# Zero matmuls and earlier transposes in the opening, and three issuing queues for the last tile's packing

### What does this kernel compute?

```python
e = jnp.stack([tbl_0[ids[:, 0]], ..., tbl_25[ids[:, 25]]], axis=1)      # (2048, 26, 128)
all_vecs = jnp.concatenate([r_dense_proj[:, None, :], e], axis=1)       # (2048, 27, 128)
interactions = jnp.einsum('bnd,bmd->bnm', all_vecs, all_vecs)
rows, cols = np.triu_indices(27, k=1)
z = jnp.concatenate([r_dense_proj, interactions[:, rows, cols]], axis=1)
h = jnp.concatenate([z, r_dense_proj], axis=1)                          # (2048, 607)
h = jnp.maximum(h @ W_top1 + b_top1, 0.0)                               # 512
h = jnp.maximum(h @ W_top2 + b_top2, 0.0)                               # 256
y = h @ W_top3                                                          # (2048, 1)
```

### Which lines change?

VectorE writes zeros into one chunk of `packed_lo` as its first instruction, and TensorE runs 19 matmuls on them (10, 4 and 5) around the first spreads of indices. The spreads 2 and 3 go from ahead of the selections to after selection 2 and 5. The four groups of transposes of tile 0 go from after selections 34, 38, 42, 46 to after 22, 26, 30, 36. For the last tile, the twelve packing DMAs are issued by SyncE, GpSimd and ScalarE, four each, where SyncE and GpSimd issued six each.

```diff
+END_BY_SP, END_BY_POOL, END_BY_ACT = (0, 1, 4, 5), (2, 3, 6, 7), (8, 9, 10, 11)
...
-    out = [("ids", 0), ("ids", 1), ("lead", 0, HALF_CHUNKS), ("table_hi", 0, 0), ("table_lo", 0, 0),
-           ("lead", HALF_CHUNKS, THIRDS), ("table_hi", 0, 1), ("table_lo", 0, 1), ("ids", 2), ("ids", 3)]
+    out = [("zeros", 10), ("ids", 0), ("zeros", 4), ("ids", 1), ("lead", 0, HALF_CHUNKS), ("zeros", 5),
+           ("table_hi", 0, 0), ("table_lo", 0, 0), ("lead", HALF_CHUNKS, THIRDS), ("table_hi", 0, 1), ("table_lo", 0, 1)]
...
-    for at, u in ((18, 4), (23, 5), (34, 6), (36, 7), (44, 8), (60, 9)):
+    for at, u in ((2, 2), (5, 3), (18, 4), (23, 5), (34, 6), (36, 7), (44, 8), (60, 9)):
...
-    for at, step in ((34, clump(0, 0)), (38, clump(0, 1)), (42, clump(0, 2)), (46, clump(0, 3))):
+    for at, step in ((22, clump(0, 0)), (26, clump(0, 1)), (30, clump(0, 2)), (36, clump(0, 3))):
...
-                    for n in LAST_BY_SP:
+                    for n in LAST_BY_SP if t == TILES - 2 else END_BY_SP:
...
-                for n in LAST_BY_POOL:
+                for n in LAST_BY_POOL if t == TILES - 2 else END_BY_POOL:
...
+            def work_on_zeros(n):
+                pe.wait_ge(s_zeros, 1)
+                for _ in range(n):
+                    nc.tensor.matmul(bank_m[:, 0:COLS], packed_lo[:, 0, 0:P], packed_lo[:, 0, :], start=True, stop=True)
...
+            def pack_end():
+
+                act.wait_ge(s_g_act, 2 * TILES)
+                act.wait_ge(s_g_dve, 2 * TILES)
+                for n in END_BY_ACT:
+                    pack_part(act, TILES - 1, n).then_inc(s_last_act[PLACED[n][0]], 16)
...
             def last_split(k):
-                for who, done in ((LAST_BY_SP, s_last), (LAST_BY_POOL, s_last_pool)):
+                for who, done in ((LAST_BY_SP + END_BY_SP, s_last), (LAST_BY_POOL + END_BY_POOL, s_last_pool),
+                                  (END_BY_ACT, s_last_act)):
                     count = sum(PLACED[n][0] == k for n in who)
                     if count:
-                        act.wait_ge(done[k], 2 * 16 * count)
+                        act.wait_ge(done[k], 16 * count)
...
+                    if step[1] == 0:
+                        pack_end()
                     last_split(*step[1:])
...
+            nc.vector.memset(packed_lo[:, 0, :].bitcast(f32), 0.0).then_inc(s_zeros, 1)
             dve.wait_ge(s_iota, 2)
```

More of the change, by code:

```diff
@@ L349, in dlrm_tower @@
         s_last = [sem(f"s_last{k}") for k in range(NPAIRCHUNKS)]
+        s_last_act = [sem(f"s_last_act{k}") for k in range(NPAIRCHUNKS)]
         s_last_pool = [sem(f"s_last_pool{k}") for k in range(NPAIRCHUNKS)]
@@ L353, in dlrm_tower @@
         s_rows2 = sem("s_rows2")
+        s_zeros = sem("s_zeros")
         s_out = sem("s_out")
@@ L648, in _ @@
             for step in PLAN:
-                if step[0] == "ids":
+                if step[0] == "zeros":
+                    work_on_zeros(*step[1:])
+                elif step[0] == "ids":
                     spread_ids(*step[1:])
```

### Where does the old version spend its time?

One profiled execution on the slowest core, in us unless ns is written; L12 is line 12 of the kernel. 1 busy time (PEld: TensorE's weight loads), 2 busy tenths in 40 slices (PEclk: granted clock), 3 DMA queues, 4 the chain that ended last, 5 costly groups with the idle time before them and its releaser, 6 DMA issues.

```text
span 364.4 us, 13979 instructions
## 1 busy us (share of the span) xinstructions
PE 342.6 (94%) x6164; PEld 307.6 (84%) x6164; DVE 221.5 (61%) x452; ACT 197.9 (54%) x339; POOL 264.8 (73%) x276
## 2 busy tenths in 40 slices
PE   3979999999999999999999999999999999998886
PEld 2869888988889998899999998899888998796675
DVE  5898987855753667357656666466554676334142
ACT  4567845657736366455555366354654466465431
POOL 6777777777777777777777777777777777777430
PEclk9999999999999999999999999999999999999999
DMA  7979426433523333332343333243343333322110
GB/s 183 228 190 240 150 72 164 120 84 75 154 69 98 84 111 100 94 91 80 99 114 100 81 113 99 72 112 88 95 112 102 71 83 98 74 73 58 38 23 1
DMA packets 23104, 37.29 MB, mean 102 GB/s; under 512 B 6657, under 2 KB 14725, under 8 KB 23044
## 3 DMA queue, kind: packets, MB, share of 16 engines
q0 software_dynamic: 8576, 16.89, 18.6%
q1 hardware_dynamic: 11012, 11.64, 13.0%
q10 hardware_dynamic: 3456, 7.87, 6.8%
HBM read 33.27 MB, written 0.01 MB: 91 GB/s over the span
## 4 chain that ended last, share of the span: by engine, by line
PE 81%; DVE 8%; issue 3%; DMA 3%; POOL 3%; ACT 1%; SPq 1%; ACTq 0%; DVEq 0%
PE bank_s L534 42%; PE bank_g L582 13%; PE bank_m L601 7%; PE bank_t L564 7%; PE bank_m L644 5%; DVE onehot L821 4%; PE bank_m L590 3%; POOL gathered L503 3%; DVE lo L802 2%; DMA vecs<-products 1%; DMA products<-in_tbl 1%; PE bank_s L644 1%; PE bank_s L601 1%; PE bank_g L551 1%; DMA gathered<-in_tbl,ids_all 1%
## 5 line engine op out<-in xcount | busy, mean ns | idle before, releaser
L503 POOL DMA_INDIRECT gathered<-in_tbl,ids_all x256 | 257.0, 1004 | 79.2 <-issue 76.8
L534 PE MATMUL bank_s<-onehot,hi 125*128 125x256 f32 x656 | 173.8, 302 | 5.3 <-DVE onehot L821 3.0
L821 DVE TENSOR_SCALAR onehot<-spread,row 125x768 fp32r<-125x768 int32 (+2 forms) x262 | 135.0, 551 | 56.1 <-PE bank_s L534 50.7
L534 PE MATMUL bank_s<-onehot,lo 125*128 125x256 f32 x656 | 162.3, 282 | 0.0
L534 PEld LDWEIGHTS bank_s<-onehot,hi 125*128 125x128 f32 x656 | 124.4, 190 | 14.4 <-DVE onehot L821 6.8
L534 PEld LDWEIGHTS bank_s<-onehot,lo 125*128 125x128 f32 x656 | 125.0, 191 | 0.3
L669 ACT ACTIVATE vecs<-bank_t 128x512 f32<-128x512 f32 x64 | 78.0, 1218 | 49.1 <-PE bank_t L564 44.5
L832 DVE COPY products<-bank_g 26x416 f32<-26x416 f32 x64 | 37.7, 589 | 44.7 <-PE bank_g L582 44.1
L582 PEld LDWEIGHTS bank_g<-vecs 128*26 128x26 f32 x4096 | 44.6, 103 | 19.4 <-issue 16.8
L582 PE MATMUL bank_g<-vecs 128*26 128x26 f32 x4096 | 55.3, 191 | 3.8 <-issue 3.0
L669 ACT ACTIVATE vecs<-bank_s 128x256 f32<-128x256 f32 (+1 forms) x112 | 48.7, 605 | 11.7 <-PE bank_s L534 11.4
(11 more groups left out here) (67 smaller groups left out, 199.0 us busy)
## 6 DMA issues: line engine op xcount, KB each, us to landing
spread<-in_ids_select ACTq DMA_DIRECT2D x18, 384.0 KB
gathered<-in_tbl,ids_all POOLq DMA_INDIRECT x256
products<-in_tbl SPq DMA_DIRECT2D x8, 448.0 KB
dense<-in_dense_t SPq DMA_DIRECT2D x8, 128.0 KB, 3.8
packed<-products SPq DMA_DIRECT2D x14, 64.0 KB
products<-in_w_pairs SPq DMA_DIRECT2D x1, 768.0 KB, 6.1
spread<-in_ids_select ACTq DMA_DIRECT2D x6, 128.0 KB
packed<-products SPq DMA_DIRECT2D x42, 4.5 KB
```

The costliest lines, as they stand in the source:

```text
L503: pool.indirect_dma_start(out=gathered[:, t % 2, SLOT_OF_GROUP[g] + j, :], out_offset=None, in_=tables[f - 1][:, :], in_offset=bass.Indire ...
L534: last = nc.tensor.matmul(dst[:, at:at + COLS], part[0:SEL_P, c * D:(c + 1) * D], onehot[0:SEL_P, slot, column + j * pitch:column + j * pi ...
L821: nc.vector.tensor_scalar(onehot[0:SEL_P, slot, column:column + n * pitch].rearrange("p (k b) -> p k b", k=n)[:, :, 0:COLS], ids_of(u, SEL_P),
```

### How fast was the old version?

| | us |
|---|---|
| measured, median of 3 (lowest, highest) | 368.51 (367.96, 369.44) |
| the profiled execution, its own time | 366.26 |
| its span | 364.4 |
| TensorE matmul busy | 342.6 (94%) |
| GpSimd busy | 264.8 (73%) |
| VectorE busy | 221.5 (61%) |
| ScalarE busy | 197.9 (54%) |
| the 256 gathers on GpSimd, busy | 257.0, mean 1004 ns of one |
| TensorE matmul busy in 10 to 15, 15 to 20, 20 to 25, 25 to 30 us | 4.23, 5.00, 4.00, 3.85 |
| VectorE busy in the same four stretches | 4.87, 4.17, 4.96, 4.18 |
| TensorE idle before the last gathered group's transposes (at 339.84 us), released by the gather's DMA | 0.99 |

### What was predicted before the run?

The prediction took GpSimd's gathers to hold the end, with TensorE's opening savings mostly handed back before the last gather: 368.5 - 0.9 (GpSimd's waits) - 0.2 (tail) = 367.4 us, range 365.3 to 368.9 us.

### What happened to the run time?

The kernel now needs 0.67% more time.

| | before | after |
|---|---|---|
| median of 26 executions each (lowest, highest) | 368.94 us (366.42, 376.32) | 372.65 us (368.37, 377.11) |
| ratio after to before, 95% interval | | 1.0067 (1.0040 to 1.0095) |
| the profiled execution, its own time; its span | 366.26; 364.4 | 372.71; 370.8 |
| first pair products of tile 0 start | 54.28 us | 56.62 us |
| last table selection matmul starts | 323.95 us | 330.32 us |

The change makes the kernel slower, by 0.67%. Ratios compare executions on the same chip and leave out those over 1.5% above the fastest of their kernel, while medians are of all executions: these lie 1.0% apart. The profiled execution of before was 2.7 us faster than its median, that of after was at its median: of the 6.4 us between the two traces, 3.7 us are between the medians.

A forecast was written before the change was run, and what follows sets the result against it.

The forecast's parts named there:

- With the zeros the clock is up at the first selection.: Opening, TensorE: fast spacing from the first selection saves 1.3 us, the first selection starts up to 1.5 us sooner; 1.2 kept.
- The zeros as work in idle time, at no cost: Opening, TensorE: the sum has no cost for the zero matmuls, only savings, 2.7 us earlier at 60 us.
- The two spreads that moved: Opening, TensorE: spreads 2 and 3 placed between selections; the forecast's sum has no term for them.
- Earlier transposes, 1.5 us: Opening, TensorE: three of four transpose groups, about 0.5 us each, move into waits for VectorE, 1.5 us saved.
- Gathers hold the end, so the opening hardly matters.: End: TensorE idles 0.99 us for the last gather; only GpSimd's 0.9 us of waits can go, so 0.9 us gained.
- The tail, 0.2 us gained: Last tile's packing: chunk 0's wait of 3.95 us counts, ScalarE issues its four while otherwise idle; 0.2 us gained.
- The way to the slower side that the prediction named: Tail: ScalarE's transfers make chunk 0 land later or its issuing delays the split, some 2 us, giving 370.5 us; slower 0.07.

### Why was the prediction wrong?

It forecast 367.4 us, a small gain; the time is 372.65 us against 368.94 us, 0.67% slower by the ratio (0.40 to 0.95%). Main cause: the new opening. With the old opening put back into the changed kernel, and all else left, it took 368.68 us, ratio 1.0002 (0.9973 to 1.0032). The step that failed is the one that had the zero matmuls cost nothing, in idle time, and the clock up at the first selection, and that left the moved spreads out of the sum. In the trace tile 0's first products start at 56.62 us and not at 54.28 us, 2.3 us or 0.6% late, and TensorE, which sets the end, is never less than that behind from there to the last gathered transposes. That this lag alone makes the 0.67% is argued from its size. The lag in the two traces grows by another 4 us before the last selection, and the trace with the old opening back gains 3.5 us of lag in the same stretch, so that growth is not shown to be the change's. Point by point:

- **"With the zeros the clock is up at the first selection." Wrong.** The fast spacing came at 16.2 us, before the change at 11.3 us. The row of selections at half clock grew from 14 to 30 matmuls, at 0.09 us each 1.5 us (part of that is the execution's luck: the old opening measured again had its rise at 13.4 us). Matmuls on zeros do raise the clock: with an unbroken row of 36 the fast spacing was there at 4.9 us. In the change they come as 10, 4 and 5 with spreads and waits between, and then two more spreads stand among the first selections. In the four traces with zeros in this form the rise was at 12.9 to 16.2 us, in the three without any at 11.3 to 14.6 us: they did not bring it forward. With the two spreads back ahead of the selections it was at 12.9 us. The Trainium skill, page "TensorE: Matmul & The Clock Gate", section "What's actually happening", has it that "the default state is throttled, and activity releases the throttle". The rise at 4.9 us and the fall at 11.7 us behind a stretch of waits agree.
- **The zeros as work in idle time, at no cost: wrong.** The first ten put the first spread of indices from 3.40 to 3.62 us, and the four ahead of the second put that from 4.45 to 5.28 us, and with it ScalarE's table split and VectorE's first low part, from 5.99 to 6.83 us. The zeros alone on the old kernel let the first selection start at 9.75 us, not 8.24, and tile 0's products 1.4 us late.
- **The two spreads that moved: left out of the sum.** They used to fill a wait for ScalarE ahead of the selections. Between selections each costs 0.85 us. The first selection did start 0.5 us sooner, and by the third pair that was lost (9.57 us against 9.26 us).
- **Earlier transposes, 1.5 us: too large.** They moved by 6 to 9 us. TensorE's lag shrank from 3.0 us at 25 us to 2.3 us at 56 us, so in this trace they gave 0.7 us at most. They were not run alone.
- **"Gathers hold the end, so the opening hardly matters." Not so in most traces, and the step that hid the rest.** The 0.99 us that TensorE waited for the last gather was true of one execution, 2.7 us faster than the median; of the ten other traces only one, with 128 narrow matmuls added, has such a wait, of 0.5 us. In the trace after, GpSimd is done with its gathers at 335.3 us, the last transposes come at 344.5 us and wait for nothing. In such an execution nothing that TensorE loses is covered by a wait for a gather.
- **The tail, 0.2 us gained: wrong sign.** ScalarE's four issues take 3.9 us, end at 358.2 us and are what chunk 0's split waits for; from the products' copies to that split it is 5.77 us against 5.24 us before. The way to the slower side that the prediction named has this in it, at 2 us for the whole; with two queues back in the changed kernel the stretch was 5.49 us, so in the traces it is worth 0.3 to 0.5 us. With two queues back the kernel took 370.66 us, 1.0049 (1.0023 to 1.0075), which doesn't stand apart from the change's 1.0067.

How the opening's cost divides stays open. Without the zeros it took 369.35 us (1.0013, up to 1.0054), with the spreads put back 371.83 us (1.0063, down to 1.0027): the zeros look like the larger part, but the intervals overlap, and in the single traces either step back brought tile 0's products forward by about 1 us. The zeros alone on the old kernel gave 1.0020 (0.9975 to 1.0064). A longer instruction stream, suspected when 19 matmuls of 16 columns came out at 371.62 us (1.0040, 0.9999 to 1.0082), is not worth 2 us: with 147 of them the kernel took 368.56 us (1.0001, up to 1.0033). Why the 19 narrow ones, which delayed tile 0's products by only 0.35 us in their trace, came out as slow as the full ones is not explained.

### What carries over to other kernels?

Filler matmuls are free only in idle time that nothing waits behind: here they put off the spread behind them by 0.8 us, and broken up around the spreads they did not bring the full clock sooner. Look at when the first real matmul and the change of spacing come, not at the filler. Before calling an engine's work free because another engine holds the end, compare the profiled execution's time with the median: a wait of 1 us seen in an execution that is 2.7 us fast is no bound. An engine that issues transfers is busy with it: four small issues took ScalarE 3.9 us just ahead of its own place on the chain.

### What did the runs show that was not expected?

- TensorE pauses in rows of small matmuls with nothing to wait for: 6.0 us in all after, 3.0 us in the (fast) trace before. The last such pause, among the last products, keeps its count of TensorE's instructions when 38, 256 or 294 are added ahead: it comes after the 61st matmul of the last group but one with 38 or 294 more, 0.7 to 0.8 us, and after the 14th of the last group with 256 more, 0.2 us. That fits the loading of its instructions in 16 KB pieces, of which the queue table before counts 48; most of the other pauses keep no such place, and their cause is open. The Trainium skill, page "Runtime: NRT & Kernel Launch", section "Instruction fetch mechanics", has the same 16 KiB blocks of 256 instructions and calls the cost of crossing one "mostly hidden"; if the last pause is such a crossing, 0.7 to 0.8 us of it were not.
- These pauses, and dips of the granted clock around 30 us, differ from one trace to the next. One such dip, 32.0 to 38.9 us, put TensorE back by 2.6 us (from 2.9 to 5.5 us behind), as much as the whole change.
